# A gap in the load of the ternary weights during the first attention's values, larger parts behind it, and new orders of the engines' work

**Trace summary.** The page is one execution under the profiler, slowest core; times in us unless marked ns, Lnnn a source line. Parts: engine busy times, 40 slices in busy tenths (PEclk is TensorE's granted clock), DMA queues, the critical chain, the costliest instruction groups (busy, mean ns, idle before and its releaser), DMA issues.

```text
span 274.1 us, 6771 instructions
## 1 busy us (share of the span) xinstructions
PE 179.5 (65%) x2651; PEld 107.0 (39%) x2651; DVE 197.5 (72%) x575; ACT 160.4 (59%) x365; POOL 97.3 (35%) x158
## 2 busy tenths in 40 slices
PE   0697787688958747549788979895290606345562
PEld 0555564534336634214465544432160502113341
DVE  4958654764679997987784675569874697878882
ACT  2039678859876833025453453558888737466862
POOL 8721000289731134447110021361505270352640
PEclk9999999889988965556985999998568655555765
DMA  7944558000000000000000166100000000000001
GB/s 214 389 122 149 181 183 185 5 0 1 0 0 4 2 2 5 0 0 4 2 6 2 31 188 211 48 0 1 0 2 1 0 0 1 0 0 0 19 8 52
DMA packets 6142, 13.83 MB, mean 50 GB/s; under 512 B 1168, under 2 KB 3360, under 8 KB 5952
## 3 DMA queue, kind: packets, MB, share of 16 engines
q1 hardware_dynamic: 5792, 13.15, 15.6%
q10 hardware_dynamic: 288, 0.25, 0.3%
q0 software_dynamic: 32, 0.02, 0.0%
HBM read 12.79 MB, written 0.62 MB: 49 GB/s over the span
## 4 chain that ended last, share of the span: by engine, by line
DVE 34%; PE 30%; ACT 13%; issue 10%; POOL 9%; DMA 2%; SPq 0%; POOLq 0%; DVEq 0%; ACTq 0%
DVE stats L882 3%; PE psA L1472 3%; PE psD L1317 3%; POOL rstd L560 3%; ACT w L734 2%; PE psD L1428 2%; DMA X<-x_in 2%; PE psB L1467 2%; ACT w3c L722 2%; DVE X L1158 2%; DVE mv L885 2%; PE psD L1407 2%; PE psD L1467 2%; PE psA L1324 2%; DVE xn L895 2%
## 5 line engine op out<-in xcount | busy, mean ns | idle before, releaser
L558 POOL TENSOR_SCALAR veps<-mv 128x2 f32<-128x2 f32 x32 | 7.3, 228 | 73.8 <-DVE mv L885 72.0
L560 POOL TENSOR_TENSOR rstd<-veps,const 128x2 f32<-128x2 f32 x32 | 23.0, 717 | 2.7
L734 ACT ACTIVATE w<-vbd,const,afac 128x128 f32<-128x128 f32 x40 | 16.5, 491 | 8.6 <-DVE afac L1067 8.4
L895 DVE TENSOR_SCALAR xn<-X,mv,rstd 128x128 f32<-128x128 f32 x40 | 14.2, 404 | 5.5 <-POOL rstd L560 5.4
L570 POOL TENSOR_TENSOR xm<-xs,modB 128x512 f32<-128x512 f32 x10 | 10.5, 1051 | 20.7 <-DVE xs L1107 20.7
L1317 PE MATMUL psD<-const,pr 128*128 128x128 f32 x64 | 13.6, 359 | 5.9 <-ACT pr L850 5.9
L759 ACT ACTIVATE pr<-sub 128x512 f32<-128x512 f32 x16 | 9.9, 627 | 9.7 <-DVE sub L1128 9.7
L1317 PEld LDWEIGHTS psD<-const,pr 128*128 128x128 f32 x64 | 10.5, 189 | 10.3 <-ACT pr L850 7.4
L1324 PE MATMUL psA<-const,xn 128*128 128x128 f32 x40 | 10.2, 367 | 6.4 <-DVE xn L895 6.2
L882 DVE BATCH_NORM_STATS2 stats<-X 128x6 f32<-128x128 f32 x56 | 13.1, 276 | 0.8 <-DMA X<-x_in 0.4
L1154 DVE SCALAR_TENSOR_TENSOR qT<-psA,cols,raw 128x512 f32<-128x512 f32 x8 | 6.0, 748 | 9.9 <-PE psA L1480 5.6
(11 more groups left out here) (270 smaller groups left out, 603.3 us busy)
## 6 DMA issues: line engine op xcount, KB each, us to landing
w<-w_in SPq DMA_DIRECT2D x8, 584.0 KB, 4.0
w<-mods SPq DMA_DIRECT2D x32, 96.0 KB, 2.3
w<-w_in SPq DMA_DIRECT2D x1, 1152.0 KB, 9.8
w<-w_in SPq DMA_DIRECT2D x2, 384.0 KB, 6.5
w<-w_in SPq DMA_DIRECT2D x1, 768.0 KB, 7.1
rows<-rows_in SPq DMA_DIRECT2D x1, 768.0 KB, 9.8
X<-x_in SPq DMA_DIRECT2D x2, 256.0 KB, 4.5
out<-X SPq DMA_DIRECT2D x4, 128.0 KB, 2.0
```

Of the source, the lines that this page charges most:

```text
L560: nc.gpsimd.tensor_tensor(dst, tmp, C("minushalf")[0:tmp.shape[0], 0:n], ALU.pow).then_inc(done, 1)
L734: nc.scalar.activation(zr3[3 * c + slot][:, t * P:(t + 1) * P], z3[3 * c + slot][:, t * P:(t + 1) * P], ACT.Identity, bias=C("round"), sca ...
L895: V.tensor_scalar(xn[c][:, t, :], srcs(c, t), mv[c][:, t, 0:1], rstd[c][:, t:t + 1], ALU.subtract, ALU.mult).then_inc(S("xn_ready", c), 1)
```

**Old kernel.**

| | before |
|---|---|
| median of 2 runs | 285.01 us (283.69 to 286.33) |
| the profiled execution: its time, its span | 276.42 us, 274.1 us |
| PE, DVE, ACT, POOL busy | 65%, 72%, 59%, 35% of the span |
| mean granted TensorE clock | 0.79 |
| HBM read | 12.79 MB |

**Computes.**

```python
def _weight_quant(w):
    scale = 1.0 / jnp.clip(jnp.mean(jnp.abs(w)), 1e-05)
    return jnp.clip(jnp.round(w * scale), -1, 1) / scale

def _bitlinear(x, w, nw, b=None):
    xn = x * jax.lax.rsqrt(jnp.mean(jnp.square(x), axis=-1, keepdims=True) + 1e-08) * nw
    ...
    y = xq @ wq.T

def _attention(x, Wqkv, Wproj, bproj):
    b, t, c = x.shape
    hd = c // H
    qkv = (x @ Wqkv).reshape(b, t, 3, H, hd).transpose(2, 0, 3, 1, 4)
    q, k, v = (qkv[0], qkv[1], qkv[2])
    scores = jnp.einsum('bhqd,bhkd->bhqk', q, k) * scale
    scores = jnp.where(causal, scores, -jnp.inf)
    attn = jax.nn.softmax(scores, axis=-1)
    out = jnp.einsum('bhqk,bhkd->bhqd', attn, v)

def _forward(x, c, ...):                       # the layer with ternary weights
    h = _bitlinear(jax.nn.silu(c), wa0, na0)
    h = _hgrn_mlp(h, wa1, na1, wa2, na2)
    h = _bitlinear(h, wa3, na3, ba3)
    h = _rmsnorm(h, wr, 1e-06)
    params = _bitlinear(h, wa4, na4, ba4)
    ...
x = _L0_cond_ref(x, cond_1024, ...)            # attention, causal
x = _L1_cond_ref(x, ...)                       # linear attention
x = _L2_cond_ref(x, ...)                       # attention
x = _L3_cond_ref(x, ...)                       # _forward
```

**Change tried.** The load of w3 is cut into four parts instead of eight (one eighth, two eighths, two eighths and three eighths of the columns), and the second part is held until the values product of half 1 in the first attention is done. The waits for w3 of ScalarE and GpSimd count parts accordingly. All four strings of MERGES are replaced; in TensorE's new string the values product of half 1 stands ahead of the first scores of half 0.

```diff
 MOST = 6
-W3_LOADS = 8
+W3_CUTS = [TERN_COLS * i // 8 for i in (0, 1, 3, 5, 8)]
+W3_HELD = 1
...
-MERGES = {"PE": ("01001000111001bb00bb11010011110b0110001b00000100100110111bb110b00b00bbb1000111001b00bb11100b01001111"
+MERGES = {"PE": ("010010b0011110bbb000100111bb000bb11100010110000b100100001101bbb111bb100b001b1b1100b000011110b0101b00"
...
-          "DVE": ("010b01100010011b00111111000001100001bb0b000000111bbb111100b1b0010000000000b1bbb11111111b0bb110110011"
+          "DVE": ("010b011000111000bbbb00110000b00011100100bb110011100000b1111b11b0011b00000001110bb01b01110011111b000b"
...
-          "ACT": ("01b100000111bb010000b110111101b000000100b00b110111bb111b0000101111bb0b11000000000b110b0000111011111b"
+          "ACT": ("000001011111b000000bb1b0111b01110000b0b001b00011000b01111b0b10b010000111111bb11110000b0bbb1100b1111b"
...
-          "POOL": ("bb001011000b1000001111100011010000000000b10010b000100110011bbbb1111111bbbb11110b11b11111100000111000"
+          "POOL": ("0bbb100bb1100001111b0001011000000000bbb00000001110011111b11b00011bb110100b0100011110000111bbb1001111"
...
             sp.dma_start(w2[:], w2_in).then_inc(S("w2_in"), 16)
-            for i in range(W3_LOADS):
+            for i, part in enumerate(slice(a, b) for a, b in zip(W3_CUTS, W3_CUTS[1:])):
                 if i:
                     sp.wait_ge(S("w3_in"), 16 * i)
-                part = slice(TERN_COLS * i // W3_LOADS, TERN_COLS * (i + 1) // W3_LOADS)
+                if i == W3_HELD:
+                    sp.wait_ge(S("v_ready", 1), nth("v_ready", 0))
                 sp.dma_start(w3[:, part], w3_in[:, part]).then_inc(S("w3_in"), 16)
...
                 for i in ROUND_AT.get(slot, ()):
-                    pool.wait_ge(S("w3_in"), 16 * W3_LOADS)
+                    pool.wait_ge(S("w3_in"), 16 * (len(W3_CUTS) - 1))
...
                 for i in SUMS_AT.get(slot, ()):
-                    act.wait_ge(S("w3_in"), 16 * -(-(PIECES[i][1] + PIECES[i][2]) * W3_LOADS // TERN_COLS))
+                    act.wait_ge(S("w3_in"), 16 * sum(PIECES[i][1] + PIECES[i][2] > a for a in W3_CUTS[:-1]))
```

More of the change, by code:

```diff
@@ L180 @@
 BACKGROUND = [("mods", 0), ("mods", 1)] + [("background", slot) for slot in range(SLOTS)]
-MERGES = {"PE": ("01001000111001bb00bb11010011110b0110001b00000100100110111bb110b00b00bbb1000111001b00bb11100b01001111"
-                "111b11110bbb0001110bb0011bbb1b0b10b1bbb01001bbbbb0100bbbb010110bbb01011001011bb010010100000010b00b01"
-                "011b11100100011100010101110001111001111000000001110111001111111110000001100111b000000110011110011111"
-                "000001010110010111010100111101100000001000000111001100111000110011111111111100001101101b111"),
-          "DVE": ("010b01100010011b00111111000001100001bb0b000000111bbb111100b1b0010000000000b1bbb11111111b0bb110110011"
-                "01001111011bbbb1b1b000bbbbb10bbb11110bb00bb00b110bb0bb0110bb101b01b0b0111b0010100001110000000111100b"
-                "0b11b0001bb00111110000011001101011000000011111111100010000001111101111000101011000111000110000101111"
-                "1110001001111100010011110001110000110111000000000001111001110001111010011111100110011111111"),
-          "ACT": ("01b100000111bb010000b110111101b000000100b00b110111bb111b0000101111bb0b11000000000b110b0000111011111b"
-                "b1bbb00b0111bb1b01b111b00b0100bb011b1bbb111111bbbbbb0000001bbb11bb10b0000b00b00010111100b0100000010b"
-                "11101011000011111b1b00010010111001111110000010001110011100001110011111000000011000001111111101100100"
-                "1110100011011100100111100000000110111000110000111100011000011100111001111101110011110011111"),
-          "POOL": ("bb001011000b1000001111100011010000000000b10010b000100110011bbbb1111111bbbb11110b11b11111100000111000"
-                "bb0000bbb111111101bbbbbbb00bbbb01bbb101bb10b000b111bbbbb00000111100b10b11011111001010011100000000010"
-                "101011111111111100100000100000b00010111111001111001000b000bbb111101110110000000011111100000000101111"
-                "0110100011111000001111000000011001110000001111100100011111110110000100111001110001111111b11")}
@@ new lines @@
+MERGES = {"PE": ("010010b0011110bbb000100111bb000bb11100010110000b100100001101bbb111bb100b001b1b1100b000011110b0101b00"
+                "0b11111111111bb00bb0110bb00bbb1b0110b01b1b0101bb0bb1100011b1bbbb0b011100101b00011100011000b10100b111"
+                "00b1001010000110100011b11110001100100000000001111100001111101001111010000011111110000000110001110100"
+                "11111111100111100010011100b10000010000111b1100110000000011110111011100111110110001011111110"),
+          "DVE": ("010b011000111000bbbb00110000b00011100100bb110011100000b1111b11b0011b00000001110bb01b01110011111b000b"
+                "b0bbbb11b1b11110111bb00b00001111bb1bbbb0bb0bb011100011bbb101bbb100101101bb01000000000111b11b0000010b"
+                "b1111110000111110001100011000000111bb000111000011100111110000001011001100100001110000001110111101111"
+                "1001110011110010111100011001010110001100001000101011000010000111111011001111000110111111111"),
+          "ACT": ("000001011111b000000bb1b0111b01110000b0b001b00011000b01111b0b10b010000111111bb11110000b0bbb1100b1111b"
+                "b11100b0bb00b10bbbb1111110000bbbb01111b01bbb100000b0110b111b1bbbb100000b11101001001100b00b1111011100"
+                "0000011101001001100111111000000001111001110000011b00011011001111000000000001100111011100101110111111"
+                "1b00011011001110111110001000000101011010100000100101100001111011111bb1000001111010011111111"),
+          "POOL": ("0bbb100bb1100001111b0001011000000000bbb00000001110011111b11b00011bb110100b0100011110000111bbb1001111"
+                "1bbb110000001b111bbb11bbb111101bb0000bbbbb1bb01bb11bb00110111b000bb0b11100100111b000111000b111100001"
+                "11000000010010111111001100110000001001011000b111101111b101011100010000111100000000000001110111111001"
+                "111101110011b1100001110000100010010001111111000b000010011b000000111111111111110110011100110")}
```

**After the run.** The edit cost 2.3% of the run time.

The kernel after has a median of 280.06 us over 11 executions (278.71 to 284.09). The kernel before, run ten times beside or ahead of them, has 281.17 us, but spread from 273.66 to 286.33. The ratio of after to before is 1.0233, with a 95% interval of 1.0191 to 1.0276, so the kernel got slower, by about 2%; that ratio takes of each kernel only the executions near its fastest, and here this decides it, because two of the ten executions of before took under 274 us and none of the kernel after did. Over all 33 executions of the kernel before in this study eight took under 276 us, and the median is 280.06 us, the same as that of the kernel after: what was lost are the fast executions.

What follows compares the result with a forecast made beforehand. Until about 50 us the first attention was taken as the bound, its two halves alternating and TensorE, VectorE and ScalarE handing on to each other. Sum: 285.0 - 2.0 + 1.0 - 1.0 = 283.0 us, range 277.0 to 288.5.

Steps and rivals of the forecast that it cites:

- Step one of the prediction: In half 1's values product of the first attention, holding the w3 load removes TensorE's 2.03 us stop; gain up to 2.0 us.
- Step two: At ScalarE's first and third-slot sums, larger w3 parts each can cause 1 to 2 us of waiting; 1 us loss taken.
- Step three: Up to the end, the orders move norms, sums and chain steps among the gaps; 1 us gain, with a wide range.
- A slower way: Larger loads delay TensorE's instructions in later stretches and ScalarE waits at both sums; 4 to 6 us more, 290 us; slower 0.13.

Runs made afterwards that it cites:

- old late orders: Engine orders of the kernel before, behind half 1's values and half 0's second scores step; first addition to end took 222.4 to 226.6 us in three profiles.
- new early order: Order of the kernel after until half 1's values and half 0's second scores step are taken; with the old order behind it and the old load, median 282.11 us.

**Why the prediction was wrong.**

The prediction was 283.0 us, a little faster than a level of 285.0 us, with 2.0 us gained from a stop of TensorE, 1.0 us lost to waits for larger parts and 1.0 us gained by the orders. The median came out at 280.06 us, inside the range of 277.0 to 288.5, but against the kernel before it is a loss: ratio 1.0233 (1.0191 to 1.0276).

**The main cause.** The first attention ran at half of TensorE's clock and lost 4.5 us. TensorE's granted clock falls to 0.50 (1.2 GHz) from about 26 to 43 us of the kernel after, where the profiled execution of the kernel before holds 1.00 (2.4 GHz) until past 50 us. In the 16 us from 28 to 44 TensorE does 313 products instead of 426, and half 0's first addition to X comes at 53.5 us instead of 49.0. Of that lag 3.3 us are there when 729 products are done (44.7 us against 41.4), and the other 1.2 are a stop right behind them that the profile of before does not have; such a stop came in all seven profiles with the dip and in none of the three without. That 4.5 us is more than the 2.1 us by which the whole profiled execution is longer; the rest gives 2.4 us back. What a dip costs is shown with the orders held equal: two kernels whose instructions and orders are the same until that addition reached product 729 at 41.4 us with the clock at 1.00 and at 44.7 us with the clock down from 28.3 to 41.9 us, so this dip cost 3.3 us there. They reached the addition at 49.1 and 57.2 us; the other 4.8 us are a stop of 3.0 us behind that product and a second dip.

The whole time goes with the clock too. The executions of the kernel before spread from 271.9 to 287.9 us; in the 23 of them whose mean clock is on record, 0.738 goes with 283.5 us and 0.807 with 271.9, correlation -0.84. The kernel after has the dip in its profile, and in 12 recorded executions its mean clock never passed 0.784 and its time never fell under 278.5 us. What went are the best executions, not the typical one: both medians are 280.06 us, that of before over 33 executions. That the unprofiled executions of the kernel after had this dip is inferred from their mean clock, and that the new orders bring it is not shown (see "What stays open").

**Step one of the prediction: the stop comes from the weight traffic, so holding the load removes it.** Wrong. With the load held and the old orders kept, TensorE stopped at the same instruction for 1.85 us, while no weights were moved. The stop belongs to the count of TensorE's instructions: 348 products had run when it came, before, after and with the hold alone, and a second came behind product 729. That TensorE's instructions come late, as the prediction supposed, holds: in all 19 such stops of ten profiles, behind 221, 348 or 729 products, TensorE went on 1.17 to 1.44 us after a packet of 16 KB had ended on the DMA queue for instructions. That they come late because of the load is what failed: the packet itself took 0.92 us with the load held and 1.32 us beside it, and the stop only went from 2.03 to 1.85 us. The change of orders only put another step there: scores instead of values. The prediction took "waited for nothing that the profile shows" beside a running load for cause and effect. It also read the stop as coming behind 81 pieces of half 1's values, a count of the chain of waits alone; 126 of the 128 products had run. The 2.0 us gain did not arise: in place of one stop of 2.0 us there were two, of 1.0 and 1.2 us.

**Step two: ScalarE's sums wait 1 to 2 us for the larger parts.** It did not happen. The parts landed in 6.0 and 7.4 us, near the estimates of 6 and 8, but ScalarE came to its first sums at 27.8 us, later than the 22.1 of before and not earlier as the prediction had it, and to the third slot's at 35.7 us, with no idle time ahead of either. The 1.0 us taken for this wait measured nothing. No part of the load of w3 in the loss shows: with the load of before and only the orders new, the profiled execution took 278.76 us against 278.56 of the kernel after, and reached the first addition at 53.1 us; its four executions reach up to 288.24 us.

**Step three: the orders are worth 1 us of gain up to the end.** Not borne out, and its size came from no measurement. From the first addition to the end the kernel before takes 225.1 us and the kernel after 222.7, but over ten profiles this part takes 222.4 to 226.6 us with the old late orders and 222.7 to 226.3 with the new, so no gain shows. Stretch by stretch the change is not small: 3.2 us lost up to half 1's second addition, 4.3 gained up to the linear attention's, 3.0 lost up to the second attention's, 4.2 gained behind it. The first of these stretches was 27.6 to 28.0 us in three profiles with the old late orders and 31.2 to 31.7 in seven with the new, whatever the clock had done before. Part of that first loss, as far as one profile shows, is GpSimd rounding weights beside VectorE's normalisation (four tiles in 3.05 us instead of 1.11); moved away, the tiles were quick again at 1.11 us, but VectorE then waited 3.75 us for a result that stood behind the moved rounding in GpSimd's queue, and the stretch stayed at 31.6 us. The Trainium skill, "SBUF — State Buffer", section Who interferes with whom, says that a `tensor_scalar` of VectorE can take the pair of ports that it shares with GpSimd; the trace agrees, with 3.05 against 1.11 us.

**What was left out.** The prediction did not speak of the clock, though the page of before showed it falling in other stretches, and it took 285.0 us from two executions as the level when the kernel ranges from 271.9 to 287.9. That the median of 280.06 us lies near the forecast of 283.0 is therefore luck: the level was 4 to 5 us too high (281.17 us beside the kernel after, 280.06 over 33 executions), and none of the three terms came out. A slower way was named (stops in later stretches and waits at both sums, 290 us), but not this one.

**What stays open.** The clock fell between 26 and 30 us in all six profiles that begin with the new orders and in one of four that begin with the old. That the new early order makes the dip more likely is what these ten suggest, not something they settle. Neither about 2 us of idle time nor 0.9 us of full-size dummy products between half 1's values and the first scores kept the clock up. The Trainium skill, "TensorE: Matmul & The Clock Gate", section on the HAM clock gate, says that activity releases a clock that is otherwise throttled, and that the number of products at the lower clock differs between runs of the same kernel. The two executions that share their orders, and keep or lose the full clock at 28.3 us, agree with the second statement. As to the first, the traces show only this: in the kernel after TensorE had no idle time from 23.9 us to the fall of the clock at 26.3 us and beyond, with a stop of 1.0 us just before, and in the kernel before it stood idle for 2.0 us from 24.2 us and kept the full clock. Also open is why an instruction packet comes late: the stop behind 729 products was nothing in one kernel and 3.0 us in another with the same orders.

**What to carry to other kernels.**

Before a stop of TensorE with no visible cause is put down to a transfer beside it, count the instructions ahead of it in two profiles and look for a packet on the instruction queue that ends shortly before TensorE goes on: if the count is the same while the step is another, the load is not its cause and a new order puts another step there. Where the times of one kernel spread over 5%, set them against the mean granted clock of each execution first, and judge a change of order by stretches between fixed milestones in several profiles, as a single profile can be 8 us from the next with the same instructions. Moving helper work off one collision helps only if its new place is not ahead of something that the path waits for.

**What the runs showed of the hardware that was not expected.**

- TensorE stops behind the same number of products whatever they are: 221, 348 and 729 here, for 0 to 0.9, 0 to 2.1 and 0 to 3.4 us. With the load held the stop behind 348 still lasted 1.85 us. In 19 of 19 stops it went on 1.17 to 1.44 us after a packet of 16 KB on the instruction queue had ended.
- One execution can keep the full clock to 52 us, and another with the same orders run at half of it from 28 to 42 us; the difference was 3.3 us when 729 products were done, and 8.1 us, 3% of the kernel, at half 0's first addition, with a stop of 3.0 us and a second dip in between.
- Beside GpSimd's rounding of the weights, VectorE's normalisation of a 128x128 tile took about 0.8 us instead of 0.3.
